# Moving the four layer norms' subtract-and-scale from ScalarE to GpSimd, one tensor_scalar per tile

### Which function is being tuned?

```python
def _layernorm(x, axis=-1, eps=1e-05):
    m = jnp.mean(x, axis=axis, keepdims=True)
    v = jnp.var(x, axis=axis, keepdims=True)
    return (x - m) / jnp.sqrt(v + eps)
...
x = x + _L0_attn_a_ref(_layernorm(x, axis=-1), ...)   # 16 heads, window of 32
x = x + _L0_ffn_ref(_layernorm(x, axis=-1), ...)      # fp4 linear, silu gate
x = x + _L0_attn_b_ref(_layernorm(x, axis=-1), ...)   # one head, causal
x = x + _L0_ffn_ref(_layernorm(x, axis=-1), ...)
```

### What was edited?

GpSimd no longer forms the negative mean and its product with the root. After the root it takes each tile, subtracts the mean and multiplies by the root, in one `tensor_scalar` per tile with two per-partition scalars. ScalarE's eight operations per turn are gone from its list. The waits that guarded the output tile move along.

```diff
-            def rstd(T, s, lag, mv, ve, nm, rstd, nb):
+            def normed(T, s, lag, x, mv, ve, rstd, out, read):
                 T.wait(done[s.format("aggr")], lag)
-                T.wait(done[s.format("xn")], lag + 1)
-                pool.tensor_tensor(nm, ln_zero[:], mv[:, :, 0], ALU.subtract)
                 pool.tensor_tensor(ve, mv[:, :, 1], ln_eps[:], ALU.add).then_inc(done[s.format("ve")], 1)
                 T.wait(done[s.format("ve")], lag)
                 pool.tensor_tensor(rstd, ve, minus_half[:], ALU.pow).then_inc(done[s.format("rstd")], 1)
                 T.wait(done[s.format("rstd")], lag)
-                pool.tensor_tensor(nb, nm, rstd, ALU.mult).then_inc(done[s.format("nb")], 1)
+                T.wait(done[read], lag + 1)
+                for i in range(TILES):
+                    z = pool.tensor_scalar(out[:, i], x[:, i], mv[:, i, 0:1], rstd[:, i:i + 1], ALU.subtract, ALU.mult)
+                z.then_inc(done[s.format("xn")], 1)
...
-                if T.on(LAG_A1): a_rstd_nb(T)
-                if T.on(LAG_F[0]): f_rstd_nb(T, 0)
-                if T.on(LAG_F[1]): f_rstd_nb(T, 1)
+                if T.on(LAG_A1): a_normed(T)
+                if T.on(LAG_F[0]): f_normed(T, 0)
+                if T.on(LAG_F[1]): f_normed(T, 1)
                 if T.on(LAG_F[0]): x_scaled(T, 0)
...
-                if T.on(LAG_B): b_rstd_nb(T)
+                if T.on(LAG_B): b_normed(T)
...
-            def normed(T, s, lag, x, rstd, nb, out, read):
-
-                T.wait(done[s.format("nb")], lag)
-                T.wait(done[read], lag + 1)
-                for i in range(TILES):
-                    z = act.activation(out[:, i], x[:, i], ACT.Identity, bias=nb[:, i:i + 1], scale=rstd[:, i:i + 1])
-                z.then_inc(done[s.format("xn")], 1)
...
-                if T1.on(LAG_A1): a_normed(T1)
...
-                if T1.on(LAG_F[0]): f_normed(T1, 0)
...
-                if T1.on(LAG_F[1]): f_normed(T1, 1)
...
-                if T1.on(LAG_B): b_normed(T1)
...
-                T.wait(done[s.format("nb")], lag + 1)
+                T.wait(done[s.format("xn")], lag + 1)
                 for i in range(TILES):
                     z = dve.bn_stats(bn[:, i], x[:, i])
```

More of the change, by code:

```diff
@@ L171, in build @@
         a_mv = sb("a_mv", [P, TILES, 2])
-        a_ve, a_nm, a_rstd, a_nb = (sb(f"a_{n}", [P, TILES]) for n in ("ve", "nm", "rstd", "nb"))
+        a_ve, a_rstd = (sb(f"a_{n}", [P, TILES]) for n in ("ve", "rstd"))
         a_xn = sb("a_xn", [P, TILES, D])
@@ L205, in build @@
         f_mv = sb("f_mv", [P, 2, TILES, 2])
-        f_ve, f_nm, f_rstd, f_nb = (sb(f"f_{n}", [P, 2, TILES]) for n in ("ve", "nm", "rstd", "nb"))
+        f_ve, f_rstd = (sb(f"f_{n}", [P, 2, TILES]) for n in ("ve", "rstd"))
         f_xn = sb("f_xn", [P, 2, TILES, D])
@@ L233, in build @@
         b_mv = sb("b_mv", [P, TILES, 2])
-        b_ve, b_nmean, b_rstd, b_nb = (sb(f"b_{n}", [P, TILES]) for n in ("ve", "nmean", "rstd", "nb"))
+        b_ve, b_rstd = (sb(f"b_{n}", [P, TILES]) for n in ("ve", "rstd"))
         b_xn = sb("b_xn", [P, TILES, D])
@@ L255, in build @@
         names = """x_ln_loaded x_res_loaded out_stored
-            a_aggr a_ve a_rstd a_nb a_xn a_xt_ps a_xt qk_ps qk_clipped qk_sq a1_vec qk_n
+            a_aggr a_ve a_rstd a_xn a_xt_ps a_xt qk_ps qk_clipped qk_sq a1_vec qk_n
             v_ps v_evac qk_t_ps q_t k_st s_half s_ps mx mx1 mx2 s_shift p pt_ps pt pv a2_vec o_t_ps o_t a_out y1
-            b_vec b_aggr b_ve b_rstd b_nb b_xn b_kept b_xt_ps b_xt b_tv_ps b_tv b_s_ps b_bias b_p b_pt_ps b_pt b_out y3""".split()
+            b_vec b_aggr b_ve b_rstd b_xn b_kept b_xt_ps b_xt b_tv_ps b_tv b_s_ps b_bias b_p b_pt_ps b_pt b_out y3""".split()
         for c in range(2):
-            names += [f"{n}_{c}" for n in """f_vec f_aggr f_ve f_rstd f_nb f_xn f_kept x_inv f_xs f_xlift f_xr f_xq f_xt_ps f_xt
+            names += [f"{n}_{c}" for n in """f_vec f_aggr f_ve f_rstd f_xn f_kept x_inv f_xs f_xlift f_xr f_xq f_xt_ps f_xt
                 h_inv f_hs f_hlift f_hr f_hq f_gate f_up f_tanh f_g f_h f_ht_ps f_ht f_down y_out""".split()]
@@ L389, in rstd, with a_normed, b_normed, f_normed @@
                 T.wait(done[s.format("rstd")], lag)
-                pool.tensor_tensor(nb, nm, rstd, ALU.mult).then_inc(done[s.format("nb")], 1)
[L392 to L399, removed]
+                T.wait(done[read], lag + 1)
+                for i in range(TILES):
+                    z = pool.tensor_scalar(out[:, i], x[:, i], mv[:, i, 0:1], rstd[:, i:i + 1], ALU.subtract, ALU.mult)
+                z.then_inc(done[s.format("xn")], 1)
+            def a_normed(T):
+                normed(T, "a_{}", LAG_A1, x_ln, a_mv, a_ve[:], a_rstd[:], a_xn, "a_xt_ps")
+            def b_normed(T):
+                normed(T, "b_{}", LAG_B, y_out[:, 0], b_mv, b_ve[:], b_rstd[:], b_xn, "b_xt_ps")
+            def f_normed(T, c):
+                T.wait(done[f"f_vec_{c}"], LAG_F[c] + 1, len(F_STEPS), F_STEPS.index("x_amax") + 1)
+                normed(T, "f_{}_%d" % c, LAG_F[c], y_in[:, c], f_mv[:, c], f_ve[:, c], f_rstd[:, c], f_xn[:, c],
+                       f"f_xs_{c}")
             def x_scaled(T, c):
```

### What did one profiled run look like?

How to read it: one execution, slowest core, us unless ns; L and a number is a source line. 1 busy time by engine, 2 the same in 40 slices (tenths; PEclk the granted TensorE clock), 3 DMA queues, 4 the chain that set the end, 5 groups by cost and what they waited for, 6 DMA issues and landing times. The chain is left out here.

```text
span 1005.7 us, 33492 instructions
## 1 busy us (share of the span) xinstructions
PE 852.9 (85%) x12145; PEld 608.1 (60%) x12145; DVE 816.6 (81%) x2886; ACT 650.5 (65%) x1506; POOL 500.6 (50%) x902
## 2 busy tenths in 40 slices
PE   0577899999989899999999999999999898887755
PEld 0344566667666666666666666666666666665543
DVE  7356798988888789899988888988888888887542
ACT  0255677767777677777777777777677777775331
POOL 5113355545565455555555555555455555554431
PEclk9997999999999799999999999999999999999766
DMA  2000001110011011110011110111100111100000
GB/s 56 17 17 2 22 29 34 34 34 17 24 34 33 29 34 34 33 34 28 16 31 34 34 34 29 33 34 35 34 24 17 33 35 33 34 23 28 22 16 17
DMA packets 42916, 28.60 MB, mean 28 GB/s; under 512 B 3648, under 2 KB 42752, under 8 KB 42752
## 3 DMA queue, kind: packets, MB, share of 16 engines
q1 hardware_dynamic: 41808, 25.91, 8.4%
q10 hardware_dynamic: 944, 0.54, 0.2%
HBM read 9.66 MB, written 4.19 MB: 14 GB/s over the span
## 5 line engine op out<-in xcount | busy, mean ns | idle before, releaser
L421 POOL TENSOR_TENSOR f_hs<-f_h,h_inv 128x704 f32<-128x704 f32 x64 | 88.7, 1386 | 148.7 <-DVE h_inv L851 148.7
L429 POOL TENSOR_TENSOR f_hq<-f_hr,h_short 128x352 f32<-128x352 f32 x128 | 99.0, 785 | 100.2 <-DVE f_hr L674 100.2
L1029 PEld LDWEIGHTS ps_x<-wd_t,f_ht 128*128 128x128 f32 x768 | 105.5, 200 | 43.3 <-ACT f_ht L471 17.5
L1029 PE MATMUL ps_x<-wd_t,f_ht 128*128 128x128 f32 x768 | 117.0, 291 | 7.5 <-ACT f_ht L471 7.5
L1029 PE MATMUL ps_g<-wgu_t,f_xt 128*128 128x352 f32 x256 | 106.0, 496 | 0.7 <-ACT f_xt L471 0.7
L768 DVE TENSOR_REDUCE mx<-ps_s 128x8 f32<-128x512 f32 x128 | 81.4, 657 | 27.9 <-PE ps_s L1029 27.9
L1029 PE MATMUL ps_u<-wgu_t,f_xt 128*128 128x352 f32 x256 | 99.6, 471 | 0.0
L471 ACT ACTIVATE probs_t<-ps_pt 128x512 f32<-128x512 f32 x128 | 77.5, 606 | 33.5 <-PE ps_pt L1107 33.5
L1161 PE MATMUL ps_x<-ident,f_hq 128*128 128x128 f32 x384 | 69.6, 292 | 29.0 <-POOL f_hq L429 16.5
L491 ACT ACTIVATE f_tanh<-ps_g 128x352 f32<-128x352 f32 x128 | 60.5, 473 | 47.4 <-PE ps_g L1029 44.5
L471 ACT ACTIVATE f_ht<-ps_x 128x384 f32<-128x384 f32 x128 | 62.8, 491 | 40.7 <-PE ps_x L1161 40.6
(11 more groups left out here) (184 smaller groups left out, 2235.5 us busy)
## 6 DMA issues: line engine op xcount, KB each, us to landing
f_res<-y_in SPq DMA_DIRECT2D x64, 128.0 KB, 2.0
x_ln<-in_L_attn_a_x_dram SPq DMA_DIRECT2D x32, 128.0 KB, 3.5
x_res<-in_L_attn_a_x_dram SPq DMA_DIRECT2D x32, 128.0 KB, 2.4
b_res<-y_out SPq DMA_DIRECT2D x32, 128.0 KB, 3.6
out_dram<-y_out SPq DMA_DIRECT2D x32, 128.0 KB, 1.8
ffn_raw<-in_L_ffn_w_down_dram ACTq DMA_DIRECT2D x1, 176.0 KB, 6.1
ffn_raw<-in_L_ffn_w_gate_dram ACTq DMA_DIRECT2D x2, 64.0 KB, 4.7
ffn_raw<-in_L_ffn_w_up_dram ACTq DMA_DIRECT2D x2, 64.0 KB, 5.3
```

What stands on the lines that cost most here:

```text
L421: pool.tensor_tensor(f_hs[:, c].rearrange("p (b k) -> p b k", k=FP4_BLOCK), f_h[:, c].rearrange("p i (b k) -> p (i b) k", k=FP4_BLOCK), h_ ...
L429: pool.tensor_tensor(f_hq[:, c, i, 0:FF].rearrange("p (b k) -> p b k", k=FP4_BLOCK), f_hr[:, c, i * FF:i * FF + FF].rearrange("p (b k) -> ...
L1029: return pe.matmul(out, lhsT, rhs, start=start, stop=stop, skip_group_check=True)
```

### What were the times without the change?

| | before |
|---|---|
| median of 3 runs | 1001.42 us |
| profiled execution, own time | 1007.46 us |
| its span | 1005.7 us |
| PE busy | 852.9 us (85%) |
| DVE (VectorE) busy | 816.6 us (81%) |
| ACT (ScalarE) busy | 650.5 us (65%) |
| POOL (GpSimd) busy | 500.6 us (50%) |

### What was expected?

VectorE was taken to bound the steady part; GpSimd's list grows 0.9 us before the first scaling, delaying VectorE about 0.1 us in each of 32 turns, 3 us in all: 1004 us, range 992 to 1018.

### Did it help?

Run time went up by 10.2%.

The changed kernel takes 1103.12 us (median of 4 runs, 1099.82 to 1106.25) against 1001.36 us before: a ratio of 1.1016, 95% interval 1.0977 to 1.1056. It is slower by about 102 us, or 3.2 us in each of 32 turns. The span of the profiled execution is 1098.1 us (1005.7 before).

The account below looks back on a forecast made before the run.

Parts of the forecast that it names:

- The price: GpSimd's new operation on a 128-column tile: about 0.40 us, estimated from two-input operations, perhaps nearer 0.3 us.
- Where VectorE waits: Normed tiles ready for VectorE's maxima; only the first scaling late, by 0 to 0.3 us, about 3 us in all.
- The way to a slower time: A two-scalar-column tensor_scalar takes 0.5 us or more, scaling 0.6 us late each turn: 1020 us; slower by over 0.5%: 0.34.
- Relief of ScalarE buys little: ScalarE's list loses about 0.44 us per tile, 3.5 us per turn; little gained, its next work waits for others.
- The collision with VectorE's 704-column operation: A small operation under that VectorE operation took 0.75 us in place of 0.2; this can now hit a norm.
- The fourth norm's slack: The fourth norm, not among the three ahead of the first scaling, has slack behind it; no size given.

### Why was the prediction wrong?

The prediction was no change, 1004 us with a range of 992 to 1018; the kernel takes 1103.12 us, 10.2% more. The main cause is the length of GpSimd's new operation. A `tensor_scalar` with two scalar columns takes 0.79 us on a tile of 128 by 128. Six of them, two for each of three norms, stand close together in GpSimd's list, and VectorE needs the tiles of the last two norms as soon as they are made. With a `tensor_tensor` of 0.40 us in the same places, mean subtraction left out, the kernel took 1012.09 us against 1004.89 us before, and VectorE's waits for normed tiles fell from 55.5 to 1.1 us in 800 us.

- **The price: the step that failed.** The prediction took 0.40 us per tile, scaled from GpSimd's two-input operations, and thought that one tensor input might bring it to 0.3 us. It is 0.79 us. The three early norms' tiles cost 1.96 + 1.57 + 1.57 = 5.1 us per turn in place of 2.4 us, and GpSimd's net extra work is some 3.6 us per turn in place of 0.9 us. The estimate was good for the operation that it was scaled from (399 ns measured), but the change uses another. The Trainium skill, GPSIMD Engine Reference, section 4.1 Engine selection, says that one-input elementwise work on GpSimd runs at roughly line rate. The runs here do not bear this out for `tensor_scalar`: with one tile as input it took 0.55 to 0.79 us on 128 columns, more than the 0.40 us of the two-input `tensor_tensor`.
- **Where VectorE waits: missed with it.** The prediction looked at GpSimd's multiplication by the inverse (the scaling) behind the norms, and held that normed tiles are ready when VectorE asks for them. They had been just in time: in the kernel before, VectorE's maximum began 0.07 us after ScalarE had ended its tiles. In the turn of the changed kernel that was read, VectorE waits 1.02 us for the first feed-forward tile pair, 1.17 us for the second and 0.25 us for the scaling: 2.44 us, or 78 us if each of 32 turns has it. The trace's own sum over the whole span is 71.6 us for the tiles and 9.0 us for the scaling. With the two feed-forward norms alone on GpSimd the kernel took 1066.03 us; with the first attention's norm alone 1025.12 us, since it delays the others through the list (1004.89 us before).
- **TensorE's clock: not foreseen.** VectorE's waits leave TensorE idle for about 2.1 us in each of the 25 turns from 150 to 900 us. In ten of them its granted clock is then 0.50 of full speed, 1.2 GHz, for some three microseconds, which brings VectorE a further wait of 1.57 us in the turn that was read. With 30 matmuls whose result nobody reads laid into that gap, the clock stayed at 1.00 and the kernel took 1081.10 us: about 26 us of the loss, at most, are the clock's.
- **The way to a slower time: right in kind, too small.** The prediction named a `tensor_scalar` of 0.5 us or more as its strongest way to a slower time, with 1020 us. The operation took 0.79 us, and the 1020 us counted only a late scaling.
- **Relief of ScalarE buys little: no gain was seen.** ScalarE did 103 us less; with the short operation it has the same relief and the kernel is still 0.6% slower than before, though no run gives the relief alone.
- **The collision with VectorE's 704-column operation: held.** The prediction said that an operation that lies beside it can take longer. The pair of tiles that meets it takes 1.96 us, the others 1.57 us. The Trainium skill, SBUF — State Buffer, section Who interferes with whom, says that a VectorE instruction with two SBUF inputs contends with a GpSimd instruction that reads SBUF; the trace agrees, with these numbers.
- **The fourth norm's slack: held as far as the trace shows.** In the changed kernel one wait of 1.0 us in the whole span is put down to the tiles of the second attention's norm.

### What carries over to other kernels?

Price an operation from the same operation on the same engine, not from a neighbour: on GpSimd here a `tensor_scalar` with two scalar columns costs twice a `tensor_tensor` of the same size. Work that goes from an engine with slack to another one with slack is judged by what stands behind it in the new engine's list and by how just in time that was, not by busy shares. When a new wait leaves TensorE idle, look at its granted clock in the microseconds that follow, and in more turns than one; the stall can cost a second time.

### What did the hardware show that was not expected?

- GpSimd on 128 by 128 f32 tiles: `tensor_tensor` 401 ns; `tensor_scalar` with one constant and one operation 550, one scalar column and one operation 612, two constants and two operations 654, two scalar columns and two operations about 790 ns.
- Two scalar columns: 480, 587 and 790 ns for 32, 64 and 128 columns.
- TensorE idle for 2.10 us, then granted 0.50 of its clock from 526 to 529 us; the same gap in 25 turns was followed by this in ten. 960 more matmuls in all made the kernel faster, 1081.10 against 1103.12 us, measured in different sets of runs (ratios to the kernel before 1.0759 and 1.1016).
